# Second normalisation of a four-layer graph network: centring tokens and a two-part LSTM state in one PSUM bank

## The edit

ScalarE copies one tile of `X` after each of the LSTM items 40 to 55 into the order of the state (into tile `t + 2` of `X`, or the ring). TensorE centres this copy and both state parts in one accumulation, so the sums of GpSimd and VectorE go. The normalised tile is in the state's order, and VectorE's product writes it back in the order of `X`. Two groups of `keep_warm` matmuls go as well.

```diff
-        cent = sb("cent", [P, P])
+        cent = sb("cent", [P, P], F32R)
...
+        def quad(x, t):
+
+            return x[:, cols(t // 2, GRP * N)].rearrange("f (b n) -> f b n", b=GRP)[:, :, cols(t % 2, W // GRP)]
+
+        def moved(t):
+
+            return X[:, cols(t + 2, W)] if t + 2 < T else ring[:, 14 + t % 2, :]
+
+        def by_batch(x):
+
+            return x.rearrange("f (n b) -> f b n", b=GRP)
+
+        MOVE_AT = 40
...
-            for c in range(T):
-                pool.wait_ge(s["h_done"], NTH[4, 3, c // 4, 0] + 1)
-                lo, hi = hl_lo[:, cols(c, W)].bitcast(F32), hl_hi[:, cols(c, W)].bitcast(F32)
-                pool.tensor_tensor(hl_sum[:, cols(c, W)], hi, lo, ALU.add).then_inc(s["hl_sum"], 1)
...
-                    pool.wait_ge(s["ln2"], t + 1)
+                    pool.wait_ge(s["ln2"], t // 2 * 2 + 2 if isinstance(t, int) else T)
...
-            def add2(t, u):
-                v = v_r(u).rearrange("f (b n) -> f b n", b=PAIR)
-                x = X[:, cols(t, W)].rearrange("f (b n) -> f b n", b=PAIR)
-                r = u % (GRP // PAIR)
-                dve.wait_ge(s["hl_sum"], t + (2 - r))
-                return dve.tensor_tensor(v, x, pairs(hl_sum, t, r), ALU.add)
-            norm("2", add2)
+            for t in range(T):
+                dve.wait_ge(s["rs2"], t + 1)
+                dve.tensor_tensor(quad(X, t), by_batch(bank[t % 4][:, :]), by_batch(sq_r(t % 4)), ALU.mult)                   .then_inc(s["ln2"], 1)
...
             for k in range(n_item):
                 lstm(k)
+                n = k - MOVE_AT
+                if 0 <= n < T:
+                    t = 2 * (T // 2 - 1 - n // 2) + n % 2
+                    if n == 0:
+                        act.wait_ge(s["y0_done"], T)
+                        act.wait_ge(s["w_l"], T + 2 * (STEPS - 2))
+                    elif n % 2 == 0:
+                        act.wait_ge(s["moved"], n)
+                    act.activation(moved(t).rearrange("f (n b) -> f n b", b=GRP),
+                                   quad(X, t).rearrange("f b n -> f n b"), ACT.Copy).then_inc(s["moved"], 1)
             squash(n_item - 1)
             act.preload_act_table_set("natural_log_exp_and_others")
-            norm("2")
+            for t in range(T + 1):
+                if t < T:
+                    act.wait_ge(s["cen2"], t + 1)
+                    if t == 2:
+                        act.wait_ge(s["h_new"], n_item)
+                    if t >= 4:
+                        act.wait_ge(s["ln2"], t - 3)
+                    act.activation(sq_r(t % 4), bank[t % 4][:, :], ACT.Square).then_inc(s["sq2"], 1)
+                if t >= 1:
+                    v = t - 1
+                    act.wait_ge(s["var2"], v + 1)
+                    act.activation(sq_r(v % 4), bank[4 + v % 4][:, :], ACT.Ln, bias=cst[:, 0:1]).then_inc(s["lg2"], 1)
+                    act.wait_ge(s["lg2"], v + 1)
+                    act.activation(sq_r(v % 4), sq_r(v % 4), ACT.Exp, scale=-0.5).then_inc(s["rs2"], 1)
...
-            pe.wait_ge(s["gates_read"], n_gate)
-            keep_warm(bank[6][:, :], 3)
-            keep_warm(bank[6][:, :], 2)
-            norm("2")
+            for t in range(T + 1):
+                if t < T:
+                    if t == 0:
+                        pe.wait_ge(s["moved"], T)
+                    if t % 4 == 0:
+                        pe.wait_ge(s["h_done"], NTH[4, 3, t // 4, 0] + 1)
+                    if t < 4:
+                        pe.wait_ge(s["gates_read"], bank_read[t // 2, t % 2])
+                    else:
+                        pe.wait_ge(s["ln2"], t - 3)
+                    mm(bank[t % 4][:, :], cent[:, :].bitcast(F32), moved(t), True, False)
+                    for x in (hl_hi, hl_lo):
+                        ins = mm(bank[t % 4][:, :], cent[:, :], x[:, cols(t, W)], False, x is hl_lo)
+                    ins.then_inc(s["cen2"], 1)
+                if t >= 1:
+                    v = t - 1
+                    pe.wait_ge(s["sq2"], v + 1)
+                    if v < 4:
+                        pe.wait_ge(s["gates_read"], bank_read[2 + v // 2, v % 2])
+                    else:
+                        pe.wait_ge(s["lg2"], v - 3)
+                    mm(bank[4 + v % 4][:, :], mean1[:, :], sq_r(v % 4)).then_inc(s["var2"], 1)
```

More of the change, by code:

```diff
@@ L169, in build_program @@
         HID = (H1A, H1B)
-        hl_sum, = stage(("hl_sum", [P, TOK], F32))
         with ExitStack() as second:
@@ L197, in build_program @@
                   "z1_copied", "z1_low", "gates_ready", "gates_read", "prod", "c_done", "tc_ready", "h_new",
-                  "h_high", "h_done", "hl_sum"]
+                  "h_high", "h_done", "moved"]
         names += ["xs_a", "q_pe", "k_pe", "v_pe", "q_hi", "k_hi", "q_lo", "k_lo", "v_c", "stk00", "stk01", "stk10", "stk11", "s_done",
@@ L1266, in body @@
                             pe.wait_ge(s["ln" + r], t - 3)
-                        mm(bank[u][:, :], cent[:, :], v_r(u)).then_inc(s["cen" + r], 1)
+                        mm(bank[u][:, :], cent[:, :].bitcast(F32), v_r(u)).then_inc(s["cen" + r], 1)
                     old = older(t, u, k, 1, T, 4)
```

## The program it belongs to

```python
def _layernorm(x, axis=-1, eps=1e-05):
    m = jnp.mean(x, axis=axis, keepdims=True)
    v = jnp.var(x, axis=axis, keepdims=True)
    return (x - m) / jnp.sqrt(v + eps)
...
    for p in range(1, MAX_SKIP + 1):          # MAX_SKIP = 4
        nw = Tv // p
        wins = h[:, :nw * p, :].reshape(Bv * nw, p, Hd)
        last = _lstm_last(Wih[p - 1], Whh[p - 1], bih[p - 1], bhh[p - 1], wins)
        idx = jnp.arange(nw) * p + (p - 1)
        h = h.at[:, idx, :].set(last.reshape(Bv, nw, Hd))
...
x = _layernorm(x + _L1_gnn_ref(x, adj, ...), axis=-1)   # the second normalisation
x = _layernorm(x + _L2_gnn_ref(x, L2_gnn_W, adj), axis=-1)
```

## Baseline

| what | value |
|---|---|
| time, median of 3 runs | 875.22 us (873.67 to 878.62) |
| profiled execution: time, span | 876.13 us, 874.3 us |
| busy: TensorE, VectorE, ScalarE, GpSimd | 92%, 77%, 74%, 24% of the span |
| mean granted TensorE clock | 0.978 |
| last Tanh of the LSTM, then the table load | at 478.40 for 0.63 us, then 1.28 us |
| first Square of the second normalisation | at 488.38 |
| 473 to 484 us: busy TensorE, VectorE, ScalarE, GpSimd | 4.56, 10.90, 2.12, 9.91 us |

### Profiler output for the unedited kernel

How to read it: one execution, slowest core, us unless ns; L and a number is a source line. 1 busy time by engine, 2 the same in 40 slices (tenths; PEclk the granted TensorE clock), 3 DMA queues, 4 the chain that set the end, 5 groups by cost and what they waited for, 6 DMA issues and landing times.

```text
span 874.3 us, 16915 instructions
## 1 busy us (share of the span) xinstructions
PE 808.0 (92%) x4890; PEld 626.3 (72%) x4890; DVE 676.9 (77%) x1648; ACT 643.7 (74%) x1473; POOL 210.6 (24%) x266
## 2 busy tenths in 40 slices
PE   7998998988999999999998778999999998999995
PEld 6984337888778889998785226666666674598895
DVE  4878795766698988877668966888888886666784
ACT  3656595555798877867554577999999997858697
POOL 5620001110000202000005715445544530106400
PEclk8999998999999999999999798999999999999998
DMA  5350001000000000000000007466555630000023
GB/s 145 97 223 0 1 0 49 1 0 1 25 0 1 25 1 1 1 1 1 1 0 1 0 17 174 110 136 133 129 116 127 144 73 0 1 1 2 15 84 97
DMA packets 37797, 42.26 MB, mean 48 GB/s; under 512 B 5360, under 2 KB 23920, under 8 KB 37232
## 3 DMA queue, kind: packets, MB, share of 16 engines
q1 hardware_dynamic: 36320, 41.17, 18.7%
q10 hardware_dynamic: 1296, 0.42, 0.3%
q0 software_dynamic: 128, 0.00, 0.0%
HBM read 12.21 MB, written 4.19 MB: 19 GB/s over the span
## 4 chain that ended last, share of the span: by engine, by line
PE 53%; DVE 17%; ACT 17%; issue 9%; SPq 1%; ACTq 1%; DMA 1%; DVEq 0%
PE bank L1179 51%; ACT ring L1076 7%; DVE ring L728 2%; ACT hl_hi L1013 2%; PE bank L1428 1%; DVE ring L797 1%; ACT y_hi L1033 1%; ACT spl L1109 1%; DVE ring L763 1%; DVE hl_lo L773 1%; ACT att_out L1092 1%; ACT ring L994 1%; DVE hl_hi L771 1%; DVE pts L815 1%; SPq L402 1%
## 5 line engine op out<-in xcount | busy, mean ns | idle before, releaser
L1056 ACT ACTIVATE ring<-bank,bl 128x512 f32<-128x512 f32 (+1 forms) x252 | 153.4, 652 | 53.5 <-PE bank L1179 52.5
L1076 ACT ACTIVATE ring<-ring,den 128x256 f32<-128x256 f32 x256 | 127.5, 502 | 15.2 <-DVE den L797 15.1
L797 DVE CUSTOM_DVE_ANT_0 ring<-bank,mbias 128x256 f32<-128x256 f32 x256 | 96.3, 419 | 27.6 <-PE bank L1179 27.5
L1179 PE MATMUL bank<-hl_hi,w_hi 128*128 128x512 f32 (+1 forms) x252 | 93.4, 370 | 0.5 <-DVE hl_lo L773 0.5
L1179 PE MATMUL bank<-hl_lo,w_hi 128*128 128x512 f32 (+1 forms) x252 | 93.3, 370 | 0.0
L1179 PE MATMUL bank<-hl_hi,w_lo 128*128 128x512 f32 (+1 forms) x252 | 93.2, 370 | 0.0
L516 POOL CAST stk<-spl 32x1024 fp32r<-32x1024 f32 x64 | 66.1, 1033 | 78.5 <-DVE spl L833 69.0
L1428 PE MATMUL bank<-ident,ring 128*128 128x128 f32 x512 | 79.2, 278 | 4.6 <-DVE pts L815 1.7
L1179 PE MATMUL bank<-stk 128*128 128x256 f32 x256 | 72.5, 366 | 7.8 <-DVE den L797 6.0
L1179 PEld LDWEIGHTS bank<-stk 128*128 128x128 f32 x256 | 41.2, 193 | 36.8 <-DVE den L797 20.6
L1428 PEld LDWEIGHTS bank<-ident,ring 128*128 128x128 f32 x512 | 58.4, 142 | 11.5 <-DVE pts L815 7.3
(11 more groups left out here) (235 smaller groups left out, 2243.8 us busy)
## 6 DMA issues: line engine op xcount, KB each, us to landing
stk<-spl SPq DMA_DIRECT2D x192, 128.0 KB, 2.4
ring<-in_x_tok SPq DMA_DIRECT2D x32, 128.0 KB, 2.3
X<-in_x_feat SPq DMA_DIRECT2D x4, 1024.0 KB, 8.7
out_x<-ring SPq DMA_DIRECT2D x32, 128.0 KB, 1.8
ring<-in_wih_t SPq DMA_DIRECT2D x4, 256.0 KB, 2.6
ring<-in_whh_t SPq DMA_DIRECT2D x4, 256.0 KB, 2.9
adjs<-in_adj SPq DMA_DIRECT2D x1, 256.0 KB, 2.9
adjt<-in_adj_t SPq DMA_DIRECT2D x1, 256.0 KB, 3.1
```

What stands on the lines that cost most here:

```text
L797: ins = dve.tensor_tensor_reduce(pr(j0)[:, h * N:(h + 1) * N], bank[3 + j0 % 2][:, h * N:(h + 1) * N], mbias[:, r, h, :], -1.0, -NEG, ALU. ...
L1056: act.activation(ring[:, 2 * gate + u, 0:width], bank[2 * gate + u][:, 0:width], ACT.Tanh if gate == 2 else ACT.Sigmoid, bias=bl[:, p - 1, ...
L1076: ins = act.activation(pr(j0)[:, h * N:(h + 1) * N], pr(j0)[:, h * N:(h + 1) * N], ACT.Exp, scale=-1.0, bias=den[:, j0, h:h + 1], accum_ou ...
L1179: return pe.matmul(o, l, r, start=first, stop=last)
```

## Expected

The prediction took TensorE to bound the LSTM, VectorE its drain, and TensorE the normalisation after the change. From 875.2 us it took 7.2 for drain and normalisation and added 2.5 for copies: 870.5 us, range 865.5 to 875.0.

## Timing with the edit

The kernel now needs 0.52% less time.

| | before | after |
|---|---|---|
| time, median (lowest to highest) | 875.75 us (873.67 to 878.62, 7 runs) | 871.49 us (869.04 to 873.16, 7 runs) |
| profiled execution: span, mean granted clock | 874.3 us, 0.978 | 869.4 us, 0.985 |
| busy TensorE, VectorE, ScalarE, GpSimd | 808.0, 676.9, 643.7, 210.6 us | 808.9, 654.1, 659.0, 182.5 us |

The ratio is 0.9948, with a 95% interval of 0.9935 to 0.9962: 4.3 us by the medians, or half a per cent.

What follows compares the result with a forecast made beforehand.

Steps and rivals of the forecast that it cites:

- The drain shortens because VectorE no longer shares with GpSimd: End of the LSTM: VectorE products take 0.68 us, not 1.75 beside GpSimd's sums; the first Square lasts until 477.3.
- From then on TensorE is slowest, at 2.2 us per tile: Normalisation: 14 centrings at 1.33 and 16 variances at 0.86 take 32.4 us; stage ends near 512.6.
- The sixteen copies of ScalarE cost 2.5 us: LSTM: twelve copies free where TensorE paces; four in items without recurrence, where ScalarE runs back to back, cost 2.5 us.
- the lower of its two prices, 0.6: Four copies in LSTM items without recurrence: 2.4 us at a plain copy's 0.6, 4.4 at a strided pass's 1.10.
- The sum: Whole kernel: 875.2 less 7.2 for drain and normalisation, plus 2.5 for the copies, gives 870.5 us.
- the forecast's first two outcomes: Whole kernel: faster by over 0.5%, chance 0.54; within 0.5%, chance 0.38.
- The rival: LSTM: copies delay the recurrence everywhere, 17.6 us against 7.2 gained, 885.6 us; chance of slower by over 0.5%: 0.08.

## Review

### Why the prediction came out right, and where it was off

The main cause of the measured 4.3 us is that GpSimd's 16 sums are gone. They ran while VectorE drained the LSTM (the last steps on cell and state, on which the last Tanh and the normalisation wait), and a VectorE step with two SBUF inputs took 1.75 us beside them, and 0.69 without them. Two runs show it from both sides. With the sums put back into the changed kernel, into a tile that nobody reads, it took 876.98 us, a ratio of 1.0012 to the kernel before and not 0.9948. With the sums taken out of the kernel before, so that it adds only the high part of the state, it took 865.57 us, a ratio of 0.9889, which is 9.7 us by the ratio and 10.6 by the medians. The sums alone thus cost about twice what the change gained, and the rest of the change gives back about 5 us (0.9948 against 0.9889).

Stage by stage, from the traces of four kernels (the Tanh early in the LSTM, the last gate, the first Square, the end of the last product):

| stretch | before | after | before, without sums | after, with sums put back |
|---|---|---|---|---|
| Tanh to last gate | 176.40 | 178.20 | 176.39 | 178.32 |
| last gate to first Square | 15.86 | 3.83 | 7.03 | 7.99 |
| first Square to end of last product | 31.44 | 36.07 | 29.86 | 38.06 |
| sum | 223.70 | 218.10 | 213.28 | 224.37 |

The sums cost 10.4 us beside the old normalisation (223.70 against 213.28) and 6.3 beside the new one (224.37 against 218.10). The rest of the change costs time in both cases: 0.7 us with the sums running, 4.8 without them. TensorE's centring has one merit of its own: the first tiles need neither the drained state nor an addition, which takes the way to the first Square from 7.03 to 3.83 us, or from 15.86 to 7.99 with the sums. It pays with slower tiles (29.86 to 36.07) and the copies (1.8). The `keep_warm` matmuls that also went are no part of the gain: in the kernel before they ended 8.45 us ahead of the first centring, which TensorE then began at a granted clock of 0.50.

Point by point:

- *The drain shortens because VectorE no longer shares with GpSimd.* Right. The forecast had 4.8 us from the start of the last gate to the end of the first Square (472.5 to 477.3); it was 4.4 (474.74 to 479.17). Its 0.68 us for an undisturbed product was read from one that began 0.17 us ahead of a sum; where no sum runs it is 0.69 as well (462.15 us in the kernel before). The Trainium skill, in "SBUF — State Buffer", section "Who interferes with whom", says that a VectorE instruction with two SBUF inputs contends with a GpSimd instruction that reads SBUF, and one with at most one does not, outside the modes that use both port pairs, which casts can enter. The trace agrees: with the sums put back, the product with one input in PSUM took 1.09 us, as in the undisturbed kernel, the products of two SBUF inputs went from 0.69 to 1.75, and the cast from 0.42 to 1.48.
- *From then on TensorE is slowest, at 2.2 us per tile.* Right: 2.18 measured, and with one float32r pass taken away 1.94 per tile and 3.2 us for the kernel. From the last gate to the end of the stage the forecast had 40.1 us (472.5 to 512.6), and the trace has 39.9.
- *The sixteen copies of ScalarE cost 2.5 us, the four at first steps (items without recurrence) alone.* The place was right, the size was off: 1.80 us in the trace, of which 1.48 went away when the copies were moved so that none stood behind a first step. A copy took 1.16 us, near the strided pass of 1.10 that the forecast named, so the lower of its two prices, 0.6, was wrong. Four at 1.16 are 4.6, and more than half of it was hidden: behind the four items ScalarE ran without a pause from 373 to 390 us and worked off a backlog that the double-buffered banks held, while TensorE ran 67 matmuls in each 10 us as in the kernel before.
- *The sum.* The forecast was a gain of 7.2 us in the drain and the normalisation, less 2.5 for the copies: 4.7 us. The traces of before and after give 7.4 (15.86 + 31.44 against 3.83 + 36.07) less 1.8, or 5.6; the profiled spans differ by 4.9, and the medians by 4.3. Of the 0.7 us between 5.6 and 4.9, 0.4 was there at the early Tanh, before the first copy, and 0.3 came behind the last product; no run shows a cause. The other 0.6 lies between the profiled executions and the medians, where the executions of one kernel spread over 4 to 5 us. So it is in part luck that the forecast's 4.7 lies nearer to 4.3 than the traces' own 5.6: the copies were priced 0.7 too high. The gain of 0.52% also lies on the border between the forecast's first two outcomes, faster by over 0.5% and within 0.5%.
- *The rival, by which all 16 copies delay the recurrence and are paid, 885.6 us.* It did not come. At items with recurrence ScalarE had 0.31 us left behind a copy, in items of 3.70 us that TensorE paced with or without it.
- What the forecast did not ask is which part of the change earns the gain. It booked the drain and the new centring as one 7.2 us. By the table above, taking away the sums alone shortens these stretches by 10.4. That kernel leaves out the low part of the state, and no run shows a kernel that keeps it at this price.

### What to carry to other kernels

Before a new scheme is built to get rid of a step, ask what that step does to its neighbours: here helper work on GpSimd, whose results VectorE never had to wait for, stretched the VectorE steps beside it two and a half times, and one run with the helper work removed, or run for nobody, prices it. Side work for an engine goes where another engine sets the pace; the same copy was nearly free in items that TensorE paced, and cost time in items where ScalarE did. The stretched VectorE steps follow the same rule: with the sums put back, four of them ran from 465.21 us in the LSTM, and VectorE's products took 1.78 us beside them, yet the way to the last gate stayed at 178.32 us, because TensorE set the pace. Moving an addition to TensorE saves the adding engine, but each added pass counts in full (0.24 us per tile here) once TensorE sets the pace.

### What the runs showed of the hardware

- VectorE and GpSimd moved in step while they shared. Four sums of GpSimd took 6.66 us, 1.67 each, and the starts of VectorE's products lay 1.68 and 1.67 us apart (474.07, 475.75, 477.42). A VectorE cast, with one input, went from 0.42 to 1.48 us. A product that had begun shortly before a sum kept its time: in the kernel before, one at 472.66 us took 0.69, with the sum at 472.82, and one at 480.41 took 0.68, with the sum at 480.58.
- The wait cost twice. Behind the 6.03 us in which TensorE waited in the changed kernel with the sums put back, its granted clock stood at 0.50 for the next 4.2 us, the lower of its two levels (1.2 GHz), and 6 matmul records fitted in and not 11; behind 1.87 us in the changed kernel it stayed at 1.00 (2.4 GHz). From the first Square to the end of the last product it then was 38.06 us (481.14 to 519.20) and not 36.07.
- A VectorE product with both inputs read at a step of 4 elements took 1.08 us, against 0.69 for consecutive ones. A ScalarE copy with a step of 256 elements took 1.16, against 0.60 to 0.63 for a Square or a Tanh on consecutive ones. The Trainium skill ("SBUF — State Buffer", section "Door 1: The DMA port swizzle") states lines of 16 bytes in SBUF and a penalty for each access that crosses to a new one. Steps of 4 float32 elements do that at every element, and the times agree with a penalty. The strided read of PSUM in the same product is not needed for it: in the kernel before, VectorE's additions read both inputs from SBUF, only `hl_sum` at a step of 4 elements, and took 1.10 us where no sum ran (506.16 us).
